# Gates, weights and statistics of the next stage at other places, and products of the identity at four stage ends

**Trace summary.** One profiled execution on the slowest core, in us unless ns is written; L12 is line 12 of the kernel. 1 busy time (PEld: TensorE's weight loads), 2 busy tenths in 40 slices (PEclk: granted clock), 3 DMA queues, 4 the chain that ended last, 5 costly groups with the idle time before them and its releaser, 6 DMA issues. The chain is left out here.

```text
span 1327.5 us, 23789 instructions
## 1 busy us (share of the span) xinstructions
PE 1185.2 (89%) x8368; PEld 1030.8 (78%) x8368; DVE 807.7 (61%) x2931; ACT 483.1 (36%) x944; POOL 247.3 (19%) x225
## 2 busy tenths in 40 slices
PE   2979999948999997999998999997999999998676
PEld 2978888947999997888897667766898887887455
DVE  6136676645566652476766576643576767776556
ACT  3524333414555552333431323231433332332542
POOL 3002212121111000112121443321212122111200
PEclk9989999967999997799997999996999998999677
DMA  3201010010000000000000000000000000000000
GB/s 132 81 22 49 15 47 0 0 48 0 2 1 2 1 2 0 1 1 0 0 1 0 1 1 2 1 1 1 1 1 0 0 1 0 1 1 0 4 10 36
DMA packets 11561, 15.67 MB, mean 12 GB/s; under 512 B 7385, under 2 KB 9007, under 8 KB 11346
## 3 DMA queue, kind: packets, MB, share of 16 engines
q1 hardware_dynamic: 10754, 12.86, 3.0%
q10 hardware_dynamic: 720, 1.66, 0.3%
HBM read 11.37 MB, written 3.15 MB: 11 GB/s over the span
## 5 line engine op out<-in xcount | busy, mean ns | idle before, releaser
L928 PEld LDWEIGHTS moe_dn<-all_w,moe_hid 128*128 128x128 f32 x2304 | 272.8, 193 | 5.5
L928 PE MATMUL moe_dn<-all_w,moe_hid 128*128 128x96 f32 x2304 | 274.3, 276 | 0.0
L863 ACT ACTIVATE moe_hid<-moe_up 128x512 f32<-128x512 f32 x288 | 169.9, 599 | 233.6 <-PE moe_up L920 221.7
L918 PE MATMUL moe_up<-front_xh,front_w1h 97*128 97x512 f32 x288 | 123.7, 430 | 1.4 <-PEq L972 0.7
L811 DVE SCALAR_TENSOR_TENSOR all_X<-moe_dn,front_gate,all_X 128x96 f32 (+1 forms) x384 | 95.2, 311 | 36.7 <-PE moe_dn L928 32.9
L920 PE MATMUL moe_up<-front_xl,front_w1h 97*128 97x512 f32 x288 | 115.4, 401 | 0.0
L919 PE MATMUL moe_up<-front_xh,front_w1l 97*128 97x512 f32 x288 | 114.9, 399 | 0.0
L1351 PE MATMUL l1c_o<-l1c_vs,l1c_pt 128*128 128x64 f32 x768 | 99.3, 286 | 7.7 <-DVE l1c_ro L1131 7.7
L1351 PEld LDWEIGHTS l1c_o<-l1c_vs,l1c_pt 128*128 128x128 f32 x768 | 96.8, 203 | 9.9 <-issue 8.0
L803 DVE SCALAR_TENSOR_TENSOR all_X<-all_b,front_gate,all_X 128x96 f32 (+1 forms) x384 | 96.7, 315 | 11.4 <-DVE all_X L811 7.7
L1097 DVE TENSOR_REDUCE l1c_nmax<-l1c_sc 128x2 f32<-128x512 f32 x96 | 61.8, 687 | 40.2 <-PE l1c_sc L1318 39.5
(11 more groups left out here) (388 smaller groups left out, 2037.6 us busy)
## 6 DMA issues: line engine op xcount, KB each, us to landing
all_w<-w SPq DMA_DIRECT2D x3, 582.0 KB
all_w<-w SPq DMA_DIRECT2D x3, 576.0 KB
all_X<-x_rows SPq DMA_DIRECT2D x2, 768.0 KB, 6.9
conv_scratch<-all_X SPq DMA_DIRECT2D x2, 768.0 KB, 3.2
all_X<-conv_scratch SPq DMA_DIRECT2D x2, 768.0 KB, 4.9
out_tokens<-l3f_y SPq DMA_DIRECT2D x5, 288.0 KB, 2.1
l0c_band<-band ACTq DMA_DIRECT2D x1, 1248.0 KB, 9.3
all_b<-b SPq DMA_DIRECT2D x3, 192.0 KB
```

Source lines behind the costliest of these rows:

```text
L863: act.activation(hid[:, n, :], up[n % UPS][:, :], ACT.Gelu).then_inc(hid_done, 1)
L918: pe.matmul(bank, w1h[:, n, :], xh[:, p, :], start=True, stop=False)
L928: last = pe.matmul(dn[e % 2][:, j * C:(j + 1) * C], hid[:, n, j * P:(j + 1) * P], w2[:, n, :], start=(k == 0), stop=(k == KC - 1))
```

**Old kernel.**

| what | before |
|---|---|
| median of 3 runs | 1327.31 us (1326.27 to 1327.48) |
| the profiled execution: time, span | 1329.28 us, 1327.5 us |
| mean granted TensorE clock | 0.927 |
| TensorE matmul / weight load busy | 1185.2 us (89%) / 1030.8 us (78%) |
| VectorE / ScalarE / GpSimd busy | 807.7 us (61%) / 483.1 us (36%) / 247.3 us (19%) |

**Computes.**

```
x = x + conv_bn_13x13_and_3x3(ln(x))          # stage l0c
x = x + moe0(ln(x))                           # 4 experts, hidden 384, top 2
x = x + attention(ln(x))                      # stage l1c: 6 heads, 256 tokens per image
x = x + moe1(ln(x))
x = x + deformable_attention(ln(x))           # stage l2c: offsets, bilinear samples, 12 heads
x = x + moe2(ln(x))
x = x + linear_attention(ln(x))               # stage l3c: depthwise 3x3 + BN, q, k, v, k'v
x = x + quantised_ffn(ln(x))                  # stage l3f: binary weights, 8 bit activations

def moe(x):
    probs = softmax(x @ gate_w + gate_b)                  # 4 experts
    mask = one_hot(top_2(probs))
    masked = probs * mask / (sum(probs * mask) + 1e-9)
    h = gelu(einsum('bsd,edh->ebsh', x, w1) + b1)
    y = einsum('ebsh,ehd->ebsd', h, w2) + b2
    return einsum('bse,ebsd->bsd', masked, y)
```

**Modification.** Seven things are changed.

- The gates are cut in two: `gate_logits` (maximum, differences, start of the ranks) and `choose_experts` (all behind the exponential). In l1c and l2c the logits are called earlier, the rest later; the turn of the tokens, its copies, the gate products and the exponential move up accordingly.
- The weights that GpSimd and VectorE prepared for l2c (three diagonals) and for l3c (batch norm folded into taps) at the end of a mixture are made by GpSimd at that mixture's start.
- In the mixture's last step the next stage's statistics come before the bias sums, its tokens before the first expert's sum, and a product of weights moves one expert ahead.
- For l3c four tiles instead of two are normalised in the mixture.
- l3c's statistics of the tiles 8 to 31 are made in two batches (8 to 15, 16 to 31), later, instead of one.
- `v_eps` and `bn_pow`, two semaphores, go.
- At the end of l1c and l2c TensorE multiplies the identity by itself 6 times, at the end of the second and third mixture 11 times; nobody reads the results.

```diff
+def stay_awake(pe, bank, ident, count):
+    for _ in range(count):
+        pe.matmul(bank[:, 0:P], ident[:, :], ident[:, :], start=True, stop=True)
...
-def choose_experts(dve, chain, F, scores, p, logit_done, gates_read, exp_done, count):
+def gate_logits(dve, chain, F, scores, logit_done, gates_read):
     chain.sync(dve.tensor_reduce(smax[:, :], scores, AX.X, ALU.max))
     chain.sync(dve.tensor_tensor(logit[:, :, :], scores, wide(smax[:, :]), ALU.subtract))
     dve.sem_inc(logit_done, 1)
     dve.sem_inc(gates_read, 1)
     for e in range(NE):
         dve.memset(rank[:, :, e], float(NE - 1 - e))
+
+def choose_experts(dve, chain, F, p, exp_done, count):
     wait(dve, exp_done, count)
...
@@ ThirdFront
-    def pool(self, pool):
+    def pool_weights(self, pool):
         pool.memset(self.mhalf[:, :], -0.5).then_inc(self.consts, 1)
         pool.memset(self.xp[:, :, :, :], 0.0).then_inc(self.consts, 1)
         pool.wait_ge(self.consts, 2)
+        for w in (2, 1, 0):
+            ins = self.make_diag(pool, w)
+        ins.then_inc(self.consts, 1)
+        pool.wait_ge(self.consts, 3)
+    def pool_rstd(self, pool):
         pool.wait_ge(self.var_done, 1)
         pool.tensor_tensor(self.rstd[:, 0:8], self.var[:, 0:8], self.mhalf[:, 0:8], ALU.pow
                            ).then_inc(self.rstd_done, 1)
-        self.make_diag(pool, 1)
-        self.make_diag(pool, 0)
...
     def dve_weights(self, dve, chain):
-        self.make_diag(dve, 2)
+        pass
@@ FourthFront: pool_weights now holds the folding that dve_weights held
+        chain.sync(pool.tensor_tensor(inv[:, :], shift[:, :], self.mhalf[0:C, 0:2], ALU.pow))
...
+        chain.sync(pool.tensor_tensor(self.wqt[:, :, :], wq[:, :].unsqueeze(1).broadcast_to([C, TAPS, INNER]),
+                                      taps[:, 0, :].unsqueeze(2).broadcast_to([C, TAPS, INNER]), ALU.mult))
+        pool.sem_inc(self.folded, 1)
...
     def dve_tokens(self, dve, chain):
         dve.wait_ge(self.rstd_done, 1)
-        for t in range(2):
+        for n in range(4):
@@ moe, GpSimd
+            if follow:
+                follow.pool_weights(pool)
...
             if follow:
                 pool.wait_ge(exp_done, STEPS - 1)
-                follow.pool(pool)
+                follow.pool_rstd(pool)
@@ moe, VectorE, step
+                if begun:
+                    begun.dve_sums(dve, ahead)
                 bias_sums(g, p, chain)
                 if not last:
                     stats_of(g + 1, chain)
                 if begun:
-                    begun.dve_sums(dve, ahead)
+                    begun.dve_tokens(dve, ahead)
                 expert_sum(g, p, 0, chain)
                 if not last:
                     apply_of(g + 1, chain)
-                if begun:
-                    begun.dve_tokens(dve, ahead)
                 expert_sum(g, p, 1, chain)
@@ moe, TensorE, step
-                    if e == NE - 1 and last and follow:
+                    if e == NE - 2 and last and follow:
                         pe.wait_ge(xt_done, STEPS - 1)
                         pe.wait_ge(gates_read, STEPS - 1)
+                        follow.pe_weights(pe)
+                    if e == NE - 1 and last and follow:
                         follow.pe_turn(pe)
-                        follow.pe_rest(pe)
...
             steps(pe, step)
+            if follow:
+                stay_awake(pe, up[0], ident, 11)
@@ l1_attention, VectorE
                 if live(st - 1):
                     norm_heads(st - 1)
+                if st == NB - 1:
+                    F.dve_gates(dve, chain)
...
                 if st == NB - 2:
                     F.dve_low(dve)
-                    F.dve_gates(dve, chain)
+                    F.dve_logits(dve, chain)
@@ l1_attention, TensorE
+                if st == NB - 2:
+                    pe.wait_ge(S["unit_done"], 3 * NB)
+                    F.pe_turn(pe)
                 if live(st):
                     turned_scores(st, 1)
...
-                if st == NB - 2:
-                    pe.wait_ge(S["unit_done"], 3 * NB)
-                    F.pe_turn(pe)
-                if st == NB - 1:
-                    F.pe_gates(pe)
...
                     unit(st + 2, 2)
+                if st == NB - 2:
+                    F.pe_gates(pe)
...
+            stay_awake(pe, sc_ps[0], ident, 6)
@@ l2_conv, GpSimd
+                if p == NP - 1:
+                    F.pool_exp(pool)
                 for i in range(2):
                     bilinear(p, i)
-            F.pool_exp(pool)
@@ l2_conv, VectorE
                     values_out(p - 1)
+                if p == NP - 1:
+                    F.dve_low(dve)
+                    F.dve_logits(dve, chain)
...
                 if p == NP - 1:
-                    F.dve_low(dve)
                     F.dve_gates(dve, chain)
@@ l2_conv, TensorE
                     conv_offsets(p)
+                if p == NP - 1:
+                    F.pe_turn(pe)
...
                     conv_keys(p)
+                if p == NP - 1:
+                    F.pe_gates(pe)
...
-                if p == NP - 1:
-                    F.pe_gates(pe)
...
             project(NP - 1, 1)
+            stay_awake(pe, qp, ident, 6)
@@ l3_conv
-    FIRST = 8
+    FIRST, SECOND = 8, 16
...
-                if st == -1:
-                    rstd_of(1, slice(FIRST, NT))
+                if st == 0:
+                    rstd_of(1, slice(FIRST, SECOND))
+                if st == 3:
+                    rstd_of(2, slice(SECOND, NT))
...
-                    ln_stats(FIRST, NT)
+                if st == 0:
+                    ln_stats(FIRST, SECOND)
+                if st == 3:
+                    ln_stats(SECOND, NT)
```

More of the change, by code:

```diff
@@ L398, in _ @@
                     work.pe_means(pe)
-def choose_experts(dve, chain, F, scores, p, logit_done, gates_read, exp_done, count):
+def gate_logits(dve, chain, F, scores, logit_done, gates_read):
     wide = lambda a: a.unsqueeze(2).broadcast_to([P, GT, NE])
-    smax, logit, prob, ge, rank, best = F.smax, F.logit, F.prob, F.ge, F.rank, F.gate[:, p, :, :]
+    smax, logit, rank = F.smax, F.logit, F.rank
     chain.sync(dve.tensor_reduce(smax[:, :], scores, AX.X, ALU.max))
@@ L410, in choose_experts @@
         dve.memset(rank[:, :, e], float(NE - 1 - e))
+def choose_experts(dve, chain, F, p, exp_done, count):
+    wide = lambda a: a.unsqueeze(2).broadcast_to([P, GT, NE])
+    smax, prob, ge, rank, best = F.smax, F.prob, F.ge, F.rank, F.gate[:, p, :, :]
     wait(dve, exp_done, count)
@@ L495, in dve_low, with dve_logits @@
                           ).then_inc(self.xl_done, 1)
+    def dve_logits(self, dve, chain):
+        dve.wait_ge(self.gates_in, 1)
+        gate_logits(dve, chain, self, self.gp.rearrange("p (t e) -> p t e", e=NE), self.logit_done, self.gates_read)
     def dve_gates(self, dve, chain):
-        dve.wait_ge(self.gates_in, 1)
-        choose_experts(dve, chain, self, self.gp.rearrange("p (t e) -> p t e", e=NE), 0, self.logit_done,
-                       self.gates_read, self.exp_done, 1)
+        choose_experts(dve, chain, self, 0, self.exp_done, 1)
     def act_weights(self, act, e):
@@ L587, in dve_weights @@
     def dve_weights(self, dve, chain):
-        self.make_diag(dve, 2)
-    def dve_rest(self, dve, chain):
         pass
@@ L597, in pe_turn, with pe_weights @@
         ins.then_inc(self.turned, 1)
-    def pe_rest(self, pe):
+    def pe_weights(self, pe):
         pass
@@ L627, in begin, with pool_weights, pool_rstd @@
         self.T, self.tp, self.bank = T, tp, bank
[L628 to L631, removed]
-        return self
[L634 to L637, removed]
+        (self.consts, self.var_done, self.rstd_done, self.xn_done, self.turned, self.folded, self.vw_in, self.step) = (
+            s.sem(f"next_{n}") for n in ("consts", "var_done", "rstd_done", "xn_done", "turned", "folded", "vw_in",
+                                         "step"))
+        return self
+    def pool_weights(self, pool):
+        taps, bn, wq = self.T["l3_taps"], self.T["l3_bn"], self.T["l3_wq"]
+        inv, shift = self.inv, self.shift
+        TAPS = KS * KS
+        chain = Chain(pool, self.consts)
+        pool.memset(self.mhalf[:, :], -0.5)
+        chain.sync(pool.memset(self.xp[:, :, :, :], 0.0))
+        chain.sync(pool.tensor_scalar(shift[:, :], bn[:, 3, :], BN_EPS, None, ALU.add))
+        chain.sync(pool.tensor_tensor(inv[:, :], shift[:, :], self.mhalf[0:C, 0:2], ALU.pow))
+        chain.sync(pool.tensor_tensor(inv[:, :], inv[:, :], bn[:, 0, :], ALU.mult))
+        chain.sync(pool.tensor_tensor(shift[:, :], bn[:, 2, :], inv[:, :], ALU.mult))
+        pool.tensor_tensor(shift[:, :], bn[:, 1, :], shift[:, :], ALU.subtract)
+        chain.sync(pool.tensor_tensor(taps[:, :, :], taps[:, :, :], inv[:, :].unsqueeze(2).broadcast_to([C, 2, TAPS]),
+                                      ALU.mult))
+        chain.sync(pool.tensor_tensor(self.wqt[:, :, :], wq[:, :].unsqueeze(1).broadcast_to([C, TAPS, INNER]),
```

(36 more changed lines are left out.)

**Forecast.** TensorE was taken to set the pace, so its stops at four stage ends and the slow clock behind them counted; savings there and in the last convolution, less +3 us for idle products, were summed to -31 us: 1296 us, range 1287 to 1307.

**Effect.** New time over old: 0.9841, so faster.

The changed kernel took 1305.50 us (median of four, 1304.56 to 1306.97) beside 1326.79 us for the kernel before: a ratio of 0.9841, 95% interval 0.9824 to 0.9858, 21.3 us less. The profiled execution took 1304.56 us, its span 1302.5 us (1327.5 before). The mean granted clock rose from 0.927 to 0.947; TensorE's busy time fell from 1185.2 to 1172.8 us, VectorE's stayed (807.7 and 808.1 us).

A forecast was written before the change was run, and what follows sets the result against it.

The forecast's parts named there:

- the main cause: Ends of attention and sampling: TensorE's waits of 7.7 and 7.6 us behind VectorE's gates should shrink to under 1 us.
- Attention's end: End of the second stage: -7 us of wait, -9 us of slow clock until the mixture, -2 us in its first products.
- the 2 us behind it: First products of the mixture that follows attention: -2 us, counted with attention's end.
- Sampling's end: End of the fourth stage (grid sampling): -7 us of wait and -4 us of slow clock.
- 55 matmuls in 10 us: After one long stop: granted clock read as 0.50, since 98 matmuls fit in 10 us at 1.00.
- The second mixture's end: Wait of 2.0 us for normalised tokens goes as GpSimd's diagonals move away; about 2.5 us of slow clock goes too.
- The forecast's strongest way to a slower kernel: Clock falls at all four ends, GpSimd stretches bias sums at two mixtures' starts: 1335 us; slower given 0.02.
- The step that failed: Last convolution: 3.92 us of statistics ahead of its second image cut to a third, against a new root wait: -2 us.
- The idle products: TensorE's idle products at the four stage ends delay the barriers: +3 us in all; the clock should mostly hold.

**Why the prediction was right, and what it had wrong.**

The forecast was 1296 us, between 1287 and 1307, faster; 1305.5 us was measured, 1.5 us inside the upper end. The direction and the main cause held, one term had the wrong sign, and the gain is 21.3 us where 31 were forecast. The forecast's terms as written add up to 32.5 us, not to 31; this slip and errors of both signs in the stages lie in the total, so that its fall into the range is in part luck.

The main cause is the two long waits behind the gates. TensorE stood 7.7 us at the end of attention and 7.6 us at the end of sampling, because VectorE computed the next stage's gates in one piece, with GpSimd's power of 2.9 us in its middle, before it normalised or added what TensorE waited for. After the change the longest waits there are 0.5 and 0.6 us. With the gates in two parts alone, the kernel took 1302.3 us against 1326.6: 24.3 us, more than the full change.

Attention's end was put at 7 us of wait and 9 us of slow clock, and 2 us in the first products behind it. The stage got 13.4 us shorter. The wait came as forecast; of the clock less came back, because it still fell in the last 5 us (0.54). Seven products of the identity in the gaps of 0.98 and 0.68 us there kept it at 1.00, and the stage took 243.5 us instead of 246.8 in the same kernel without these seven. Of the 2 us behind it at most 0.9 came: with the gates alone the second mixture took 176.9 us instead of 177.8.

Sampling's end was put at 7 and 4 us; the stage got 10.5 us shorter, and its clock held to the end. The forecast read 55 matmuls in 10 us as slow clock alone; TensorE was busy only 6.76 us of that window, so part of it was waiting.

The second mixture's end was put at 2.0 us of wait and 2.5 us of slow clock; the mixture got 5.2 us shorter, and the wait went. That GpSimd's diagonals stretch VectorE's work beside them was shown by putting them back late: the sixteen bias sums then took 8.15 us instead of 4.13, the mixture 177.3 us instead of 172.6, the kernel 1312.2 us beside 1328.6 for the kernel before. The Trainium skill's page "GPSIMD Engine Reference", section "Specifications", says that GpSimd shares its SBUF interfaces with VectorE and contends with VectorE instructions in a 2-port perf mode or with two SBUF inputs. By that row the bias sums, which read the bias and the tokens, are such instructions, and the trace agrees with the 8.15 us. The four normalised tiles, 3.69 us beside the diagonals and 1.05 us without, read one tensor; whether that row covers them no run here shows.

The forecast's strongest way to a slower kernel was that this stretch moves to the start of the two mixtures. It did: the sums took 8.31 and 5.93 us there instead of 4.13. But TensorE's waits for the mixtures' tokens grew by 0.5 us only (14.6 to 15.1 us), so it cost next to nothing. The third mixture's gain of 2.2 us was not in the sum; TensorE's wait ahead of the last convolution's first product went from 2.56 to 0.59 us.

The step that failed is the last convolution, forecast at -2 us; it got 5.3 us longer. The forecast set the statistics ahead of the second image, cut to a third, against a wait for the new reciprocal root. It did not see who else waits: the root stood ahead of the diagonal values of the image in GpSimd's list, waited there for VectorE's statistics, and held those values back while TensorE needed them, 2.7 us at the first batch and 5.5 us at the second, with the clock at 0.50 for 5 us behind it. With these two calls exchanged the stage took 136.7 us instead of 141.4; with the split undone 137.9 us. Nor were the 2 us there to win: the two batches of statistics together take 4.01 us where the one took 3.92, and TensorE waits for VectorE's filtered image (`l3c_ykv`) ahead of most images, which follow each other every 7.71 us before as after. With the calls exchanged the clock stood at 1.00 where it had fallen before the change, and the stage was no shorter than the 136.1 us before.

Not forecast at all was the quantised layer at the end, whose instructions the change doesn't touch: 100.2 us against 98.5 before and 96.4 with the gates alone; the 100.2 and the 96.4 came again in a second profile. It goes with the granted clock 7 to 13 us into the stage, 0.50 in the slower and 1.00 in the faster ones. Why the clock comes back early in some programs and late in others is not settled; 14 products ahead of the stage gave its first 7 us the clock, and it took 99.6 us instead of 99.9.

The idle products were put at +3 us, with the clock mostly held by them or by the missing waits. Taken out of the changed kernel they made no difference (1305.6 us), and put alone into the kernel before none either (ratio 1.0004). With GpSimd's order in the last convolution mended, the kernel without them took 0.9753 of the time before, with them 0.9841, or 0.9817 without one execution of 1311 us: there they cost some 0.5%. In the profiles that is 1.3 us in attention, 2.2 in sampling and 3.2 in the last stage, less 1.9 lost in the others. They did hold the clock at most ends: put alone into the kernel before, they brought the first 10 us behind all four ends to 1.00, from values between 0.66 and 0.83. What that gave (sampling 3.5 us shorter) the other stages took back (attention 2.8 us longer, the last two stages 1.4 and 1.6).

**What to carry to other kernels.**

Cut a dependent chain at its longest latency and put other work of the same engine in between: here that brought 24.3 us, and it was all of the measured gain. The other moves paid only with GpSimd's order mended and the idle products out (0.9753 against 0.9815 for the cut chain alone). When a piece of work moves, look at the lists of every engine that takes part in it: here GpSimd, with its calls in one order, passed VectorE's delay on to TensorE (5.5 us). Before you count work as saved, ask which engine paces the stage: statistics cut in two on the engine that others wait for are as long as before. Weigh idle products by a run without them: here they raised the granted clock at most stage ends, and no kernel with them was shown to be faster than the one without any.

**What the runs showed of the hardware that was not expected.**

The clock fell in attention's last 5 us (0.54) though TensorE's longest stop there was 0.98 us and it had been busy 4.02 us of the 5 us before. In the quantised layer at the end the same instructions took 96.4 or 100.2 us, repeatably for a given program, and that went with the clock, 0.50 or 1.00, in one stretch of 6 us. Sixteen bias sums on VectorE took 4.13 us alone, 8.31 and 8.15 us beside GpSimd's diagonals (4.85 and 4.92 us).
